# Attention output laid by channels through transfers instead of turned by TensorE

## The diff under test

The weighed values o_raw are no longer turned. After each group one transfer spreads the denominators (row 8 of each 32-row block) over 8 partitions each into den_t, and four transfers copy the 8 value rows of each block into attn_t, which now lies by channels; w_o is loaded with its rows in the matching order. Once per element VectorE takes the reciprocal of den_t, multiplies, and keeps the minimum for the flag. Besides: the set of light steps and the fourth KV piece's step are others, the products with Wg and Wfv are done in two halves, two steps apart, TensorE's second round of maxima is issued behind d's product, and VectorE computes mix ahead of the maxima (and the fourth bias, g_c and write_out later).

```diff
-LIGHT = (2, 8, 10, 18, 38, 42, 48)
+LIGHT = (2, 4, 8, 10, 12, 20, 24, 26, 28, 38, 48, 50)
-KV_STEP = [30, 32, 40, 40]
+KV_STEP = [30, 32, 40, 42]
+ATTN_STEP = (16, 30, 42)
+LAST_HEADS = ((0, 1), (2, 3))
+        def turn_values(eng, group, j):
+            p0 = 32 * group + HD * j
+            eng.dma_start(attn_t[p0:p0 + HD, :, :].rearrange("p h l -> p (h l)"), o_raw[32 * j:32 * j + HD, :])\
+               .then_inc(attn_in.sem, 16)
-            yield w_o[:, :, :], c["L0_xattn_Wo"].rearrange("(c p) n -> p c n", p=P)
+            wo_attn = c["L0_xattn_Wo"].rearrange("(g j u h d) n -> g u h j d n", g=GQ, j=4, u=2, h=GQ)
+            for group in range(GROUPS):
+                for h in range(GQ):
+                    yield w_o[32 * group:32 * group + 32, h, :], wo_attn[group // 2, group % 2, h]
+            def turn_attn(b, group, heads_of=range(4)):
+                if group == 0 and b > 0:
+                    sp.wait_ge(den_seen.sem, den_seen.at(b - 1))
+                    sp.wait_ge(wo_done.sem, wo_done.at(b - 1))
+                sp.wait_ge(o_kept.sem, o_kept.at(b, group + 1))
+                src = o_raw[HD:P:32, :].rearrange("p (a n) -> p a n", a=1).broadcast_to([4, HD, 512])
+                sp.dma_start(den_t[32 * group:32 * group + 32, :, :].rearrange("p h l -> p (h l)"), src)\
+                  .then_inc(den_in.sem, 16)
+                for j in heads_of:
+                    turn_values(sp, group, j)
                         if step == 0:
+                            if c is not None:
+                                turn_attn(c, 3, range(4) if b is not None else LAST_HEADS[0])
                             if b is not None:
                                 load_stacks(b, 1)
-                            if c is not None:
-                                load_x_rows(c)
+                        if step in ATTN_STEP and b is not None:
+                            turn_attn(b, ATTN_STEP.index(step))
+                        if step == 46 and b is not None:
+                            load_x_rows(b)
...
-                if step == 28:
+                if step == 30:
                     act.wait_ge(g_done.sem, g_done.at(c))
                     nc.scalar.activation(g_tanh[:, :, :], halves(7), ACT.Tanh, scale=0.5).then_inc(gt_ready.sem, 1)
+                    if b is None and c is not None:
+                        act.wait_ge(o_kept.sem, o_kept.at(c))
+                        for j in LAST_HEADS[1]:
+                            turn_values(act, GROUPS - 1, j)
...
-                    if step == 0:
-                        pe.wait_ge(o_normed.sem, o_normed.at(c, 3))
-                        turn_output(c, 3, 5)
-                    elif step == 2:
-                        pe.wait_ge(o_normed.sem, o_normed.at(c, 4))
+                    if step == 4:
-                        turn_rows(attn, 5, attn_turned)
-                    elif step == 4:
-                        pe.wait_ge(attn_kept.sem, attn_kept.at(c))
+                        pe.wait_ge(attn_normed.sem, attn_normed.at(c))
                         product_rows(attn_t, w_o, 5, wo_done)
...
                     elif step == 26:
                         pe.wait_ge(xm_ready.sem, xm_ready.at(c, 5))
-                        product(wsq["Wg"], xm[4], 7, g_done)
+                        product(wsq["Wg"], xm[4], 7, g_done, (0,))
+                    elif step == 28:
+                        product(wsq["Wg"], xm[4], 7, g_done, (1,))
...
-                        product_rows(kk_c, wsq["Wfv"], 6, ff_done)
+                        product_rows(kk_c, wsq["Wfv"], 6, ff_done, (0,))
+                    elif step == 8:
+                        product_rows(kk_c, wsq["Wfv"], 6, ff_done, (1,))
...
-                    elif step == 22:
-                        turn_output(b, 0, 6)
-                    elif step == 28:
-                        turn_output(b, 1, 5)
-                    elif step == 42:
-                        turn_output(b, 2, 5)
...
-                norm_output(...)          # after each group: a reciprocal and four multiplies
+            def norm_attn(b):
+                dve.wait_ge(den_in.sem, den_in.at(b))
+                nc.vector.reciprocal(den_t[:, :, :], den_t[:, :, :]).then_inc(den_turned.sem, 1)
+                dve.wait_ge(den_turned.sem, den_turned.at(b))
+                dve.wait_ge(attn_in.sem, attn_in.at(b))
+                nc.vector.tensor_tensor(attn_t[:, :, :], attn_t[:, :, :], den_t[:, :, :], ALU.mult)\
+                  .then_inc(attn_normed.sem, 1)
+                nc.vector.tensor_reduce(den_low[:, b % B:b % B + 1], den_t[:, :, :], AX.XY, ALU.min).then_inc(den_seen.sem, 1)
...
+                    if c is not None:
+                        scaled_rows(xn, x0, c, 1).then_inc(xn_ready.sem, 1)
                     if d is not None:
                         write_out(d)
                     if c is not None:
-                        scaled_rows(xn, x0, c, 1).then_inc(xn_ready.sem, 1)
+                        dve.wait_ge(xt_turned.sem, xt_turned.at(c))
+                        token_differences(c, 1, 5, "ln1_w", "ln1_b")
+                        shift_mix(mix, "maa_x", mix_ready)
                     if b is not None:
                         reduce_step(b, 1, general)
                         negate_shift(b, 1)
-                    if c is not None:
-                        dve.wait_ge(xt_turned.sem, xt_turned.at(c))
-                        token_differences(c, 1, 5, "ln1_w", "ln1_b")
-                    if c is not None:
-                        shift_mix(mix, "maa_x", mix_ready)
```

More of the change, by code:

```diff
@@ L154, in build @@
         o_raw = sb("o_raw", [P, 512])
-        r_den = sb("r_den", [P, B, GROUPS, 16])
-        attn = sb("attn", [P, LC, E])
-        attn_t = sb("attn_t", [P, EC, L])
+        attn_t = sb("attn_t", [P, GQ, L])
+        den_t = sb("den_t", [P, GQ, L])
+        den_low = sb("den_low", [P, B])
         row_max = sb("row_max", [P, 32])
@@ L239, in build @@
         scored, exped, weighed = sig("scored", TILES), sig("exped", TILES), sig("weighed", STEPS)
-        o_kept, o_turned, o_normed = sig("o_kept", GROUPS), sig("o_turned", GROUPS), sig("o_normed", GROUPS)
-        attn_turned, attn_kept, wo_done = sig("attn_turned"), sig("attn_kept"), sig("wo_done", 2)
+        o_kept, attn_in = sig("o_kept", GROUPS), sig("attn_in", 64 * GROUPS)
+        den_seen = sig("den_seen")
+        den_in, den_turned, attn_normed, wo_done = sig("den_in", 16 * GROUPS), sig("den_turned"), sig("attn_normed"), sig("wo_done", 2)
         xb_ready, x0_ready = sig("xb_ready"), sig("x0_ready")
@@ L884, in weigh @@
                 last.then_inc(weighed.sem, 1)
[L886 to L890, removed]
             def turn_rows(x, to, done):
@@ L897, in turn_rows, with product, product_rows @@
                 last.then_inc(done.sem, 1)
-            def product(weight, x, to, done):
-                for m in range(EC):
+            def product(weight, x, to, done, parts=range(EC)):
+                for m in parts:
                     for e in range(EC):
                         last = mm(halves(to)[:, m, :], weight[:, e, P * m:P * m + P], x[:, e, :], e == 0, e == EC - 1)
-                last.then_inc(done.sem, 2)
-            def product_rows(x, weight, to, done):
-                for lc in range(LC):
+                last.then_inc(done.sem, len(parts))
+            def product_rows(x, weight, to, done, parts=range(LC)):
+                for lc in parts:
                     for e in range(EC):
                         last = mm(halves(to)[:, lc, :], x[:, e, P * lc:P * lc + P], weight[:, e, :], e == 0, e == EC - 1)
-                last.then_inc(done.sem, 2)
+                last.then_inc(done.sem, len(parts))
             def mixes(c, pairs):
@@ L944, in score_rows @@
                         else:
-                            pe.wait_ge(o_normed.sem, o_normed.at(b, 1))
+                            pe.wait_ge(shift_kept[1].sem, shift_kept[1].at(b))
                         if general:
@@ L949, in score_rows @@
                             sub_round(a, 0)
[L950 to L959, removed]
                 if c is not None and step == 19:
@@ L1025, in side @@
                         pe.wait_ge(xm_ready.sem, xm_ready.at(c, 4))
[L1026 to L1029, removed]
+                        pe.wait_ge(w_log_ready.sem, w_log_ready.at(c))
                         product(wsq["Wr"], xm[3], 6, r_done)
@@ L1036, in side @@
                             pe.wait_ge(kv_biased.sem, kv_biased.at(f, 2))
-                        elif b is not None:
-                            pe.wait_ge(o_normed.sem, o_normed.at(b, 2))
                         else:
@@ L1069, in side @@
                             pe.wait_ge(v_kept.sem, v_kept.at(a, 1))
-                        product_rows(kk_c, wsq["Wfv"], 6, ff_done)
+                        product_rows(kk_c, wsq["Wfv"], 6, ff_done, (0,))
+                    elif step == 8:
```

(74 more changed lines are left out.)

## What the kernel has to compute

```python
# B=8, L=256, S=1601, E=256, 32 query heads, 8 key/value heads, head width 8
q, k, v = x @ Wq + bq, ctx @ Wk + bk, ctx @ Wv + bv
scores = einsum('bkgld,bksd->bkgls', q, k) * 8**-0.5 + mask
out = einsum('bkgls,bksd->bkgld', softmax(scores), v) ... @ Wo + bo
x = layer_norm(out + x) * gamma + beta
# second layer: an RWKV block over x
xa = ln(x); sx = shifted(xa) - xa
xxx = tanh((xa + sx * maa_x) @ maa_w1)            # "mix" is xa + sx * maa_x
xk, xw, xv, xr, xg = xa + sx * (maa_stack + xxx @ maa_w2)
w = exp(-exp(time_decay + tanh(xw @ td_w1) @ td_w2))
r, k, v, g = xr @ Wr.T, xk @ Wk.T, xv @ Wv.T, silu(xg @ Wg.T)
s_t = k_t v_t + w_t * s_{t-1}; o_t = r_t (u k_t v_t + s_{t-1})
x1 = x + (group_norm(o) * g) @ Wo.T
xc = ln(x1); out = x1 + sigmoid(xr2 @ Wfr.T) * (relu(xk2 @ Wfk.T)**2 @ Wfv.T)
```

## Baseline

| | before |
|---|---|
| median of three runs | 1175.34 us |
| profiled execution, own time / span | 1172.35 / 1170.4 us |
| TensorE matmul busy | 1051.3 us (90%), 7181 instructions |
| ScalarE busy | 860.6 us (74%) |
| VectorE busy | 575.3 us (49%) |
| GpSimd busy | 310.5 us (27%) |
| chain that ended last | PE 62%, ACT 23%, issue 7%, DVE 5% |
| q_stacked<-q_parts, issue to landing | 2.9 us |
| span 200 to 330 us: PE, DVE, ACT busy | 125.4, 72.2, 109.0 us |

### One profiled run, no edit

How to read it: one execution, slowest core, us unless ns; L and a number is a source line. 1 busy time by engine, 2 the same in 40 slices (tenths; PEclk the granted TensorE clock), 3 DMA queues, 4 the chain that set the end, 5 groups by cost and what they waited for, 6 DMA issues and landing times.

```text
span 1170.4 us, 18265 instructions
## 1 busy us (share of the span) xinstructions
PE 1051.3 (90%) x7181; PEld 374.4 (32%) x7181; DVE 575.3 (49%) x1095; ACT 860.6 (74%) x940; POOL 310.5 (27%) x356
## 2 busy tenths in 40 slices
PE   3298999999999999999999999999998999888776
PEld 2031223423333233323333333323331333214413
DVE  5131216455448445655546543844555354635554
ACT  2179888888878887888888987888888878882110
POOL 3650051232314041314023231414132012300330
PEclk8599999999999999999999999999999999989767
DMA  4925042621535141804263153614070225000400
GB/s 141 250 88 145 6 110 63 123 52 59 120 51 124 59 107 23 167 16 99 68 95 80 58 116 43 138 59 92 33 108 3 33 78 77 8 1 10 72 1 13
DMA packets 65375, 87.48 MB, mean 75 GB/s; under 512 B 8209, under 2 KB 48193, under 8 KB 65281
## 3 DMA queue, kind: packets, MB, share of 16 engines
q1 hardware_dynamic: 61440, 81.09, 31.7%
q0 software_dynamic: 2176, 4.11, 1.5%
q10 hardware_dynamic: 1664, 1.03, 0.4%
HBM read 50.74 MB, written 18.62 MB: 59 GB/s over the span
## 4 chain that ended last, share of the span: by engine, by line
PE 62%; ACT 23%; issue 7%; DVE 5%; DMA 1%; ACTq 1%; POOL 1%; SPq 0%; POOLq 0%; DVEq 0%
PE psum L799 61%; ACT probs L742 19%; ACT L742 1%; ACT L774 1%; DVE xa L1340 1%; ACTq L292 1%; PE psum L889 1%; DMA q_stack<-q_stacked 1%; DVE row_max L1252 1%; DVE sx L1345 1%; ACT xm L771 0%; ACT xm L774 0%; DVE mix L1349 0%; DVE vs L1366 0%; DMA ctx_t<-in_ctx_t 0%
## 5 line engine op out<-in xcount | busy, mean ns | idle before, releaser
L742 ACT ACTIVATE probs<-psum 128x1024 f32<-128x1024 f32 (+1 forms) x832 | 799.2, 1022 | 195.2 <-PE psum L799 193.0
L799 PE MATMUL psum<-probs,v_aug 128*9 128x512 f32 (+1 forms) x3328 | 416.8, 599 | 1.3 <-DVE o_raw L1300 1.2
L799 PE MATMUL psum<-q_stack,k_stack 64*128 64x512 bf16 (+1 forms) x1745 | 315.4, 392 | 55.2 <-ACT probs L742 37.8
L799 PEld LDWEIGHTS psum<-q_stack,k_stack 64*128 64x128 bf16 (+1 forms) x1745 | 80.9, 95 | 441.9 <-ACT probs L742 360.3
L799 PEld LDWEIGHTS psum<-probs,v_aug 128*9 128x9 f32 (+1 forms) x3328 | 61.6, 89 | 160.9 <-issue 151.4
L601 POOL TENSOR_TENSOR vs<-r_c,vs 128x512 f32<-128x512 f32 x64 | 86.5, 1362 | 96.4 <-DVE tmp L1527 54.0
L578 POOL TENSOR_TENSOR xm<-tmp,xa 128x512 f32<-128x512 f32 x40 | 43.5, 1106 | 235.5 <-DVE tmp L1360 235.5
L1373 DVE TENSOR_TENSOR_SCAN vs<-w_c,vs 128x514 f32<-128x514 f32 x64 | 90.1, 1408 | 21.3 <-POOL vs L592 19.3
L565 POOL TENSOR_TENSOR rstd<-moments,eps 128x2 f32<-128x2 f32 x24 | 4.7, 197 | 255.0 <-DVE moments L1326 255.0
L1300 DVE COPY o_raw<-psum 128x512 f32<-128x512 f32 x32 | 21.9, 684 | 89.7 <-PE psum L799 89.7
L1366 DVE TENSOR_TENSOR vs<-k_c,vs 128x512 f32<-128x512 f32 x64 | 61.9, 967 | 0.3
(11 more groups left out here) (181 smaller groups left out, 1062.4 us busy)
## 6 DMA issues: line engine op xcount, KB each, us to landing
vs<-v_c SPq DMA_DIRECT2D x61, 257.0 KB, 7.7
ctx_t<-in_mask SPq DMA_DIRECT2D x8, 1601.0 KB, 6.6
k_stacked<-k_parts SPq DMA_DIRECT2D x48, 200.1 KB
ctx_t<-in_ctx_t SPq DMA_DIRECT2D x24, 400.0 KB, 6.0
k_stack<-k_stacked SPq DMA_DIRECT2D x31, 300.2 KB, 6.7
q_stack<-q_stacked SPq DMA_DIRECT2D x31, 192.0 KB, 7.2
q_stacked<-q_parts SPq DMA_DIRECT2D x88, 64.0 KB, 2.9
ctx_t<-in_ctx_t SPq DMA_DIRECT2D x8, 401.0 KB, 6.4
```

Source lines behind the costliest of these rows:

```text
L742: nc.scalar.activation(probs[turn_step % NP][t][0:w, :, :], ps[t][0:w, :, :], ACT.Exp).then_inc(exped.sem, 1)
L799: return nc.tensor.matmul(dst, lhsT, rhs, start=start, stop=stop)
```

## Forecast, written ahead of the run

TensorE was taken to bind wherever a side product stands, ScalarE elsewhere. From 1175.3 us, 18 for turns and 6 for mix came off and 2.5 for the last turn went on: about 1153, given as 1152 us, range 1139 to 1168.

## On the chip

Change in run time: -0.75%.

| | before | after |
|---|---|---|
| median | 1174.92 us (5 runs: 1172.66 to 1175.34, and one of 2866.32) | 1165.57 us (5 runs, 1163.84 to 1166.92) |
| ratio | 1 | 0.9925, 95% interval 0.9907 to 0.9942 |
| profiled execution, own time / span | 1172.35 / 1170.4 us | 1166.92 / 1165.1 us |
| TensorE matmul busy / weight loads busy | 1051.3 / 374.4 us | 1043.2 / 355.6 us |
| ScalarE / VectorE busy | 860.6 / 575.3 us | 860.1 / 590.2 us |

The kernel became faster by 9.4 us by the medians, 0.75% by the ratio. Between the two profiled executions the difference is 5.3 us: 9.4 us were gained in the stretch of exponentials and 1.5 us ahead of it, and 5.5 us were lost behind it.

What follows compares the result with a forecast made beforehand.

Steps and rivals of the forecast that it cites:

- I take about 18 us as gained: TensorE's removed turns of o_raw (20.6 us) and attn (5.2 us), 25.8 us together; about 18 us expected off the path.
- TensorE binds wherever a side product stands: Steady turns: TensorE sets the pace at side products, ScalarE elsewhere; ScalarE idles 195 us before exponentials for TensorE's scores.
- Mix ahead of the maxima: Mix computed before the second maxima should remove the 6.2 us TensorE waited for it, over eight waits.
- The other moves: Split products, moved KV piece and more light steps: levelled load against costlier alternation, nearly cancelling, a few us either way.
- The last turn: Exposed stretch from copy of o_raw to product with w_o: 4.8 us becomes about 7.3 us, 2.5 us more.
- The strongest way to the other side: Late values at step 4 and alternating scores in light steps, 17 us more, giving about 1180 us; no separate chance.

## Afterwards

### Why the prediction missed the size

The prediction was 1152 us, 23 us less; the kernel takes 1165.57, 9.4 us less. The direction was right, the size was not.

**The main cause.** The change takes 25.8 us of transposes from TensorE, and almost all of that was time TensorE had to spare. With the rest of the change undone, so that only the transfers stood in the transposes' place, the kernel took 1171.88 us; with dummy transposes put back into that kernel it took 1175.34. The transposes were worth 3.5 us by these medians, with an interval of about 1 to 6, and in the steady turns of the pipeline 0.44 us per element (127.66 to 127.22 us). ScalarE's idle time before the exponentials, 195.2 us in the kernel before, was still 194.2 us with the transposes gone.

The four transposes at each of five steps can be judged one by one, by the time from the first exponential of that step to the first one two steps later (a pair of steps). At step 2 nothing moved at all. At steps 22, 28 and 42 the next pair of steps gave the gain back exactly. The timelines of 22 and 28 show why: after its side work TensorE must score two tiles, the second waits for a PSUM bank until ScalarE has finished two exponentials (about 1.9 us), and the weighing stands behind that tile. It starts 2.3 us after the first of these exponentials does, with the transposes and without them. TensorE's waits for probabilities rose from 37.9 us with the dummy transposes to 53.6 without. Only at step 0, where the four transposes stand behind a full product of 2 us, was the gain kept: the pair of steps went from 5.27 to 4.84 us.

**The step that failed** is "I take about 18 us as gained", of the 25.8 us of transposes. The prediction left out the places at two of the five steps, where ScalarE runs without gaps, and took the others as gained in full. Three places at full length are 15.5 us by its own rows (25.8 less 5.2 and a quarter of 20.6), so that even by its own reasoning 18 was too much; measured were 3.5. Behind it stands the premise that TensorE binds wherever a side product stands, with the 195 us that ScalarE idled for TensorE read as a sign that any shorter TensorE work helps. But a side product of 1.13 us stands at step 22, and four transposes of 0.66 us still fitted behind it for nothing. A gap of 0.43 us stands ahead of the exponentials of that step with and without the transposes, behind two weighings that stand together (1.9 us); the change doesn't shorten that block. How many of the 195 us are gaps of this kind was not measured. The small figure of waits for probabilities, 37.8 us, was read as little spare time; it became larger as soon as work was taken away.

The Trainium skill, Perfetto Trace Analysis, section Identifying the Most-Contended Engine, holds that TensorE's matmul busy share is not a good measure of its distance to the roofline. No run here measures that distance. What the traces show is that the share did not tell of spare time either: it was 90% before and after, although 160 transposes had gone.

**Mix ahead of the maxima**, taken as 6 us, from eight waits of TensorE: the pair of steps at 12 fell from 5.95 to 5.45 us, 3.5 us over seven elements. The eighth wait, in the last turn, stayed (1.2 us before, 1.4 us after). Right in kind, too large by 2.5 us. Undone on VectorE alone, it cost 10.7 us (1176.26 us), as TensorE's order had been moved with it.

**The other moves**, taken as nearly cancelling: all that the change does beside the transfers, mix with it, brought 6.3 us (1171.88 to 1165.57). Inside that sum, beside the mix, stand gains and a loss that were all taken at about zero. The new light steps helped, 2.7 us (1168.23 with the old set). The prediction feared that alternating scores and weighings costs TensorE time behind a full product. TensorE's busy time in these two did grow, by 16.9 us, but its waits for probabilities fell by 10.2 us (from 55.7 with the old set to 45.5 with the new), and ScalarE got its scores earlier: at steps 4, 20, 24 and 50, with such a product behind them, the pairs are 0.14 to 0.48 us shorter for it. The fourth KV piece at step 42 and the light step given up for it cost 6.8 us together: with the piece back at step 40 and step 42 light again, the kernel took 1158.76 us. At 40 ScalarE loads two tables (1.28 us each) around a square root, and the piece fitted in there for nothing (the pair at 40 took 7.07 us with it and without it); in the first element, which has no square root, it lengthened that pair by 1.34 us. Of the 0.92 us gained per element with the piece back, 0.56 are the piece and 0.36 the light step. The Trainium skill, ScalarE activation tables: per-element evaluation and per-set limits, section What a function is on this engine, gives 1283 ns for such a load; the trace agrees with 1283 ns. The product with Wfv in two halves was not run alone; the pairs at 6 and 8, where it stands, became 0.33 us shorter together.

**The last turn**, taken as 2.5 us: from the end of the copy of o_raw to the first matmul with w_o it went from 4.79 to 7.09 us (from its start, 5.49 to 7.78), 2.3 us, as forecast. The transfer of the denominators, issued at 1052.04 us, let the reciprocal start at 1054.96, 2.9 us later. The Trainium skill, DMA: Bandwidth & Descriptors, section Anatomy of one DMA — SWDGE (gpsimd) path, fits about 2 us of fixed cost per transfer on another issuing path, whatever its size; the 2.9 us of this one, with 64 KB, are of that order. What was left out came after: TensorE had idled 5.9 us, the granted clock fell from full to half, and the product took 3.77 us instead of 2.84, so that its sum was ready 3.2 us later than before, counted from the copy. All seven kernels with the transfers have this delay, 3.2 to 3.3 us.

From the start of the last exponential to the end the profiled execution took 5.5 us more in all. The rest of that goes with the clock: the mean granted clock there was 0.76 before (111.8 us) and 0.72 after (117.3 us), and with the same code for the last turn the kernel with the KV piece back at 40 had 0.75 and 115.0 us, and that with the dummy transposes, whose last turn has the transfers too, 0.82 and 111.3 us. No run held the clock, so how much of it the change causes is not shown.

**The strongest way to the other side**, values late by 2 us at step 4 and light steps that cost 0.3 us each, did not come: the pair at 4 took 0.48 us less. The prediction's sums have two slips. The terms of this rival, 2 us in seven turns and 0.3 us in seven light steps of each, make 28.7 us and not 17; only the larger number leads to the 1180 us that the prediction gives. And 1175.3 - 18 - 6 + 2.5 is 1153.8, not 1153. Neither moves the forecast by more than 1 us.

### What to carry to other kernels

Where two engines hand each other work through two buffers, as here, side work in a slot can be free up to the time that the partner needs for what it already holds, 1.9 us in this kernel. Before a cost is taken away, read each of its places in the timeline: what follows it in the engine's order, and what that waits for. Then look for slots that stand empty while the partner is busy with something long, as a table load, and leave work there; and when an order is changed on one engine, change it on the one that feeds it too.

### What the runs showed of the hardware

A short idle stretch of TensorE can be followed by a slower one, and need not be. In one steady turn of the kernel after, TensorE idled 1.43 and 0.52 us beside ScalarE's table loads, and the granted clock was then 0.51, the lower level of 1.2 GHz, for 3.4 us; the next turn had the same two idle times and kept the full clock. The windows of that turn, and of the last one, with the columns PE, PEld, DVE, ACT, POOL busy, granted clock, DMA share and GB/s:

```profile
518.50:520.10 1.60, 0.54 (x4) 0.19 (x4) 1.60 (x1) 1.60 (x3) 0.00 (x0) 0.97 0.07 13
520.10:523.50 3.40, 3.40 (x18) 0.44 (x16) 2.59 (x5) 1.63 (x2) 0.00 (x0) 0.51 0.00 0
1052.00:1056.00 4.00, 1.18 (x6) 0.70 (x4) 2.43 (x4) 0.60 (x1) 0.00 (x0) 0.99 0.16 33
1056.00:1062.80 6.80, 3.70 (x9) 2.99 (x10) 3.60 (x3) 0.00 (x0) 0.00 (x0) 0.51 0.00 0
```

That turn took 127.57 us instead of 125.93: two weighings together took 3.33 us where they take 1.90. Such single falls come at other places in other runs, and one kernel's executions spread over 5 us or more: the kernel before took 1170.21 us where its mean granted clock was 0.961, and 1177.54 us where it was 0.951. That is wider than several of the effects sought here. The steady turns, equal to 0.01 us from one to the next where the clock held, told them apart.
